# Pair 6's shared down projection in three fp32r passes, and two experts' down weights loaded a step later

**Trace summary.** The page is one execution under the profiler, slowest core; times in us unless marked ns, Lnnn a source line. Parts: engine busy times, 40 slices in busy tenths (PEclk is TensorE's granted clock), DMA queues, the critical chain, the costliest instruction groups (busy, mean ns, idle before and its releaser), DMA issues.

```text
span 570.9 us, 11864 instructions
## 1 busy us (share of the span) xinstructions
PE 548.1 (96%) x3888; PEld 458.5 (80%) x3888; DVE 419.4 (73%) x865; ACT 232.8 (41%) x411; POOL 321.5 (56%) x319
## 2 busy tenths in 40 slices
PE   7998989999999999999999899999999999999994
PEld 5776769779779779779778587888888888888883
DVE  5888986978977977977966687757855666666664
ACT  3434433364363363364353765133333233333331
POOL 0544493295296296297294283726666656566644
PEclk9999998999999999999999999999999999999998
DMA  7902205703707607706374623765676666665651
GB/s 256 306 9 75 75 0 42 220 0 43 218 1 151 218 3 150 218 4 157 126 273 172 221 91 111 241 206 173 195 169 163 211 190 195 189 197 182 193 176 37
DMA packets 46506, 83.55 MB, mean 146 GB/s; under 512 B 11585, under 2 KB 30529, under 8 KB 46433
## 3 DMA queue, kind: packets, MB, share of 16 engines
q1 hardware_dynamic: 38736, 64.27, 39.1%
q0 software_dynamic: 6048, 15.39, 8.9%
q10 hardware_dynamic: 1664, 3.15, 1.5%
HBM read 60.85 MB, written 22.34 MB: 146 GB/s over the span
## 4 chain that ended last, share of the span: by engine, by line
PE 77%; DVE 7%; issue 4%; POOL 4%; DMA 4%; ACT 1%; POOLq 0%; DVEq 0%; ACTq 0%
PE duo L1588 44%; PE duo L1965 8%; PE duo L1810 6%; PE duo L1644 5%; DMA out_rows<-of,seat 4%; PE duo L1666 4%; PE duo L1975 2%; PE duo L1854 1%; PE duo L1814 1%; PE duo L1748 1%; PE duo L1800 1%; POOL turned L901 1%; POOL rstd L918 1%; PE duo L1790 1%; PE duo L1706 1%
## 5 line engine op out<-in xcount | busy, mean ns | idle before, releaser
L1588 PE MATMUL duo<-w_gu_hi,xsT 128*128 x312 | 107.4, 405 | 0.0
L1588 PE MATMUL duo<-x1T,wsgu 128*128 128x512 f32 x384 | 93.2, 395 | 0.0
L1588 PEld LDWEIGHTS duo<-x1T,wsgu 128*128 128x128 f32 x384 | 71.0, 188 | 15.3
L901 POOL TENSOR_TENSOR turned<-turned,swapped 128x1024 f32<-128x1024 f32 x16 | 38.4, 2423 | 67.5 <-DVE swapped L1094 67.5
L1032 POOL DMA_INDIRECT out_rows<-of,seat x39 | 39.6, 1016 | 59.7 <-DMA out_rows<-of,seat 42.4
L1588 PEld LDWEIGHTS duo<-w_gu_hi,xsT 128*128 128x128 f32 x312 | 58.7, 188 | 11.5
L1527 DVE SCALAR_TENSOR_TENSOR eh<-duo,seat,e_act 128x512 f32<-128x512 f32 x39 | 29.3, 751 | 45.5 <-PE duo L1588 45.5
L1588 PE MATMUL duo<-w_gu,xsT 128*128 x156 | 60.8, 390 | 0.0
L1103 DVE TENSOR_TENSOR sims<-duo,causal 128x512 f32<-128x512 f32 x64 | 41.2, 686 | 15.9 <-ACT sims L662 15.8
L1965 PE MATMUL duo<-w_dn,ehT 128*128 x156 | 47.2, 303 | 3.5 <-DVE ehT_lo L1535 3.5
L1023 POOL DMA_INDIRECT xz<-xz_d,seat x39 | 45.2, 1159 | 9.2 <-issue 8.3
(11 more groups left out here) (178 smaller groups left out, 1280.9 us busy)
## 6 DMA issues: line engine op xcount, KB each, us to landing
dn_rest<-dn_lo_d SPq DMA_DIRECT2D x39, 512.0 KB, 4.4
w_gu<-L_ffn_gate_up_proj SPq DMA_DIRECT2D x8, 1024.0 KB, 8.2
x_in<-x_t SPq DMA_DIRECT2D x8, 512.0 KB, 8.3
x_res<-L_attn_x SPq DMA_DIRECT2D x8, 512.0 KB, 4.3
dn_raw<-L_ffn_down_proj SPq DMA_DIRECT2D x8, 512.0 KB, 7.5
xz_d<-zs SPq DMA_DIRECT2D x8, 512.0 KB
dn_hi_d<-dn_top SPq DMA_DIRECT2D x8, 512.0 KB, 6.4
dn_lo_d<-dn_low SPq DMA_DIRECT2D x8, 512.0 KB, 6.4
```

The source lines that it names most:

```text
L901: nc.gpsimd.tensor_tensor(turned[:, g, :, :], turned[:, g, :, :], swapped[:, g, :, :], ALU.add)\
L1588: last = mm(out_, left(a, k), right(b, k), start=start and k == 0 and n == 0, stop=stop and k == kt - 1 and n == len(PASSES) - 1)
```

**Old kernel.**

- time, median of 3 runs: 569.64 us (569.25 to 569.81)
- the profiled execution: its own time, its span: 572.99 us, 570.9 us
- mean granted TensorE clock: 0.994 of full speed
- PE (TensorE matmul) busy: 548.1 us, 96% of the span
- DVE (VectorE) busy: 419.4 us, 73%
- POOL (GpSimd) busy: 321.5 us, 56%
- ACT (ScalarE) busy: 232.8 us, 41%

**Computes.**

```python
x = layernorm(x + attn(x))                      # 8 heads of 32, group norm, gate, output projection
def ffn(x):
    logits = x @ router_w.T                     # 8 experts, top 1
    scores = sigmoid(only the top logit kept, -inf elsewhere)
    xr = x * scores                             # for each expert
    gate, up = split(xr @ gate_up_proj)         # 256 -> 2 x 512
    routed = (up * silu(gate)) @ down_proj      # 512 -> 256, summed over the experts
    shared = silu(x @ shared_gate_w) * (x @ shared_up_w) @ shared_down_w
    return shared + routed
x = layernorm(x + ffn(x))
```

**Modification.** Pair 6's hidden activations are split like those of pairs 0 to 5: four more copies on ScalarE (`h_high`) and four more subtractions on VectorE (`h_low`), and its shared down projection takes three fp32r passes in the place of one fp32 product. Its low halves go into `hT_lo3` and `hT_lo4`, which lie where the staging buffers `dn_raw` and `dn_top` lay. The final down weights of experts 5 and 6 take the same place afterwards, so their loads move from step 7 to step 9, behind pair 6's shared down.

```diff
--- before.py
+++ after.py
@@ -153,8 +153,11 @@
 
             wsgu = p_sb("wsgu", [P, 2, 2, KT, FF], F32R)
             x_res = p_sb("x_res", [P, TILES, D])
-            dn_raw = p_sb("dn_raw", [P, FT * D])
-            dn_top = p_sb("dn_top", [P, FT * D], F32R)
+            with ExitStack() as parts:
+                dn_raw = tensors(parts)("dn_raw", [P, FT * D])
+                dn_top = tensors(parts)("dn_top", [P, FT * D], F32R)
+            hT_lo3 = p_sb("hT_lo3", [P, 2, TOK], F32R)
+            hT_lo4 = p_sb("hT_lo4", [P, 2, TOK], F32R)
             dn_low = p_sb("dn_low", [P, FT * D], F32R)
 
             wqk = p_sb("wqk", [P, 2, 2, KT, D], F32R)
@@ -414,11 +417,11 @@
 
         def h_parts(f):
 
-            return 0 <= f < PAIRS - 2
-
-        def hT_lo(j):
-
-            return (hT_lo1, hT_lo2)[j // 2][:, j % 2, :]
+            return 0 <= f < PAIRS - 1
+
+        def hT_lo(f, j):
+
+            return ((hT_lo3, hT_lo4) if f == PAIRS - 2 else (hT_lo1, hT_lo2))[j // 2][:, j % 2, :]
 
         def is_slot(s):
             return 0 <= s < SLOTS
@@ -533,6 +536,9 @@
                     gate_up_in(2)
                 if t == PAIRS + 1:
                     down_in(4)
+                    sp.wait_ge(sig.dn_ps, 2 * (PAIRS - 1))
+                    down_in(5)
+                    down_in(6)
                     sums_out(t - 3)
                 if t in PARTED and len(PARTED[t]) > 1:
                     down_parts_out(PARTED[t][0])
@@ -543,8 +549,6 @@
 
                     sp.wait_ge(sig.dn_top_out, 16 * EXPERTS)
                     sp.wait_ge(sig.dn_low_out, 16 * EXPERTS)
-                    down_in(5)
-                    down_in(6)
                     down_in(7)
 
             def sums_out(p):
@@ -704,7 +708,7 @@
             def shared_act(f, j):
                 act.wait_ge(sig.gu_ps, 2 * FT * f + 2 * j + 1)
                 act.wait_ge(sig.h_ok, at(FT * f + j - 1))
-                act.wait_ge(sig.h_rest, at(min(FT * f + j - 1, FT * (PAIRS - 2))))
+                act.wait_ge(sig.h_rest, at(min(FT * f + j - 1, FT * (PAIRS - 1))))
                 nc.scalar.activation(s_act[:, j % 2, :], duo[j % 2][:, 0, :], ACT.Silu).then_inc(sig.sact_ok, 1)
 
             def h_high(f, j):
@@ -1166,7 +1170,9 @@
 
                 if h_parts(f):
                     dve.wait_ge(sig.h_top, FT * f + j + 1)
-                    nc.vector.tensor_tensor(hT_lo(j), s_act[:, j % 2, :], f32(hT_hi[:, j, :]), ALU.subtract)\
+                    if f == PAIRS - 2:
+                        dve.wait_ge(sig.dn_top_out, 16 * EXPERTS)
+                    nc.vector.tensor_tensor(hT_lo(f, j), s_act[:, j % 2, :], f32(hT_hi[:, j, :]), ALU.subtract)\
                         .then_inc(sig.h_rest, 1)
 
             def shared_sum(p, i):
@@ -1469,10 +1475,13 @@
                         choose(f)
                         group_norm(a, [1])
                         shared_product(f, 1)
+                        h_low(f, 0)
                         go_on(f)
                         find_seats(f)
+                        h_low(f, 1)
                         gated(a)
                         shared_product(f, 2)
+                        h_low(f, 2)
                         for i in range(2):
                             output_sum(a, [i])
                             statistics(a, [2 * i, 2 * i + 1])
@@ -1806,7 +1815,7 @@
                     if h_parts(f):
                         for n in parts:
                             for m, (a, b) in enumerate(PASSES):
-                                left = hT_lo(n) if a else hT_hi[:, n, :]
+                                left = hT_lo(f, n) if a else hT_hi[:, n, :]
                                 last = mm(duo[2][:, q // 2, D * (q % 2):D * (q % 2 + 1)], left[:, q * P:(q + 1) * P],
                                           wsd_s[:, b, n, :], start=n + m == 0, stop=n == FT - 1 and m == len(PASSES) - 1)
                         return last
```

**Predicted.** TensorE looked like the bound but ran level with VectorE, whose program order sets the router's start. Delays of 1.4 + 1.4 = 2.8 us above 569.64 gave 572.4 us, range 570.9 to 573.6; slower by over 0.2% had chance 0.83.

**After the run.** The kernel now needs 0.65% more time.

The changed kernel took 573.03 to 575.79 us (median 573.49 of the three undisturbed of five executions; two others, disturbed, took 1355.22 and 3020.56 us and are left out). Beside the kernel before, at 569.25 us here, the ratio is 1.0065 (95% interval 1.0043 to 1.0087): 3.7 us slower, 2.4 to 5.0. A second comparison on another chip gave 1.0073 (1.0054 to 1.0093).

What follows compares the result with a forecast made beforehand.

Steps and rivals of the forecast that it cites:

- TensorE's 1.5 us turn into waiting: Pair 6's shared down: 48 one-pass products replace 32 pass records, 1.5 us less on TensorE, which becomes waiting before pair 7's router.
- The first two subtractions make the router 1.4 us late: On VectorE ahead of the gating product, whose end releases the output projection: about 2 x 0.69 = 1.4 us later.
- The third is hidden under the wait for the projection: VectorE's third added subtraction, between pair 7's group norm and layer norm, was taken to be covered by waiting for the output projection.
- The fourth costs its wait and its work, 0.70 + 0.69 = 1.4 us: VectorE's fourth subtraction waits for ScalarE's copy, putting 1.4 us ahead of slot plan, one expert's weight split and next low halves.
- ScalarE's last copy holds back the norm about as long: ScalarE's last rounding copy delays an expert copy and the norm behind it, about as long as the fourth subtraction's 1.4 us.
- The two down loads have time: The moved down weight loads of experts 5 and 6 are first read by the slots, so they have time.
- Nothing more behind the router: Behind pair 7's router the work follows TensorE and the slots; nothing was seen that gives the 2.8 us back.
- The predicted 2.8 us: Pair 7's router starts 1.4 + 1.4 = 2.8 us later, and the whole kernel takes 2.8 us more than 569.64.

**Why the prediction was right in direction and size, and where it was not.**

The main cause: the change puts four subtractions and a wait for ScalarE into VectorE's program on the way to pair 7's router, which starts 2.25 us later, while the time that TensorE saves is spent waiting. The rest of the loss, 1.0 to 1.1 us, is the end of the kernel, where a code load now meets a scatter that the last one waits for. Together 3.2 to 3.4 us, against 3.7 us (2.4 to 5.0) measured. Times after the anchor below count from the start of VectorE's split of expert 0's gate and up weights in step 8, ahead of all that the change adds.

- **TensorE's 1.5 us turn into waiting: right.** With a one-pass product of the high halves alone in the place of the three passes, and all other work of the change kept, the router started 25.94 us after the anchor, against 25.96 with the three passes and 23.71 before. In the changed kernel the output projection waits 1.63 us for VectorE and the router's weight load 1.47 us, where it was 0.41 and 0.54.
- **The first two subtractions make the router 1.4 us late: over-sized.** With the last of the four chunks left plain, where only the first three subtractions stand, the router was 0.86 us late. Two things are missing in 2 x 0.69 us. A subtraction's row is 0.69 us long, but the next instruction starts sooner: the second subtraction starts at 336.69 us and the gating product behind it at 337.30 us, 0.61 us later. So the projection was 1.21 us late and not 1.4. And in the kernel before VectorE idled 0.23 us before pair 6's last product, a gap that the change fills: this product starts 17.32 us after the anchor in the place of 16.43, 0.89 us late. The step that failed is reading the lengths of two rows as a delay, without the distance from start to start and without the gaps on the chain behind them.
- **The third is hidden under the wait for the projection: right.** With the first two chunks left plain, the third and fourth subtractions made the router 1.53 us late, 0.14 us more than the fourth alone.
- **The fourth costs its wait and its work, 0.70 + 0.69 = 1.4 us: right.** With the last chunk left plain the router started 1.39 us earlier than with all four split. The fourth subtraction follows its own product, has nothing to do while ScalarE copies, and stands ahead of the slot plan.
- **ScalarE's last copy holds back the norm about as long: right, but it isn't what ended last.** The norm's first row on ScalarE starts 20.36 us after the anchor in the place of 18.05, 2.31 us late. ScalarE's share of the normalised rows is ready at 350.74 us, though, and VectorE, without a gap since the fourth subtraction, begins their low halves only at 351.44 us.
- **The two down loads have time: right.** Moved alone they gave a ratio of 0.9982 (0.9964 to 1.0001).
- **Nothing more behind the router: wrong.** The prediction took the rest of the kernel as shifted whole. From the last slot's hidden product to the end, the kernel before took 11.40 us and the changed one 12.39 and 12.51 us in two traces, because the last scatter but one landed after 3.51 and 3.65 us in the place of 2.52. In both, three of its 48 packets began only when a 16 KB code load ended, 2.35 and 2.57 us after the scatter's issue. With TensorE's program made longer by 28 idle transposes, the router just as late and the load 6.9 us ahead of the scatter, the scatter landed in 2.51 us and the end took 11.42 us. The times agree: this kernel's ratio was 1.0036 (1.0016 to 1.0055), that with the one-pass product, whose scatter also landed in 2.51 us, 1.0022 (1.0005 to 1.0040), and the change's 1.0065 (1.0043 to 1.0087) and 1.0073 (1.0054 to 1.0093).

The predicted 2.8 us came near the total partly by luck: one term was 0.55 us too large and another, of 1.0 us, was missing.

The code loads of the queue q8 agree with the Trainium skill: its page "Runtime: NRT & Kernel Launch", section "Instruction fetch mechanics", says that an engine's code is refilled in blocks of 16 KiB by a DMA queue that its sequencer drives, at a cost that is mostly hidden. The page of the changed kernel counts 34 packets and 0.56 MB on q8, about 16 KB each (33 and 0.54 MB before); those of the other code queue, q14, are 25 and 0.20 MB, 8 KB each. Here one block was not hidden, since it met a transfer that the end waits for. The Trainium skill's "DMA: Bandwidth & Descriptors", section "Queues, rings and completion order", says that a DMA engine takes turns between its queues a whole packet at a time. The trace agrees: counted from the scatter's issue, the load's single packet was under way from 1.40 to 2.35 us, and the first late packet of the scatter began at 2.34 us.

What stays open: which engine's code the block holds, and whether the load falls into the scatter in the executions without a profile as it does in both with one. The times are too coarse to check the two parts of the loss one by one.

**What to carry to other kernels.**

A cheaper product on the busiest engine is worth nothing where that engine's next work waits for another one: look at the wait that ends last before the next dependent instruction, and at what the cheaper form adds to the engine named there. If a split is put in, its copy and its subtraction need other work between them; a subtraction right behind its own product waits for the whole copy, 0.70 us here. Take a delay from the distance between starts and not from the length of rows: rows of 0.69 us stood 0.61 us apart. And compare traces by distances from an anchor ahead of the change, stretch by stretch to the end of the kernel, so that a small loss at the tail is not taken for part of the main one.

**What the runs showed of the hardware that was not expected.**

A change of some dozens of instructions moves the places at which program code is loaded: 56 more in TensorE's program (28 transposes with their weight loads) moved a load of the queue q8 from 1.4 us after the issue of a scatter to 6.9 us ahead of it. Such a 16 KB load took 0.95 and 1.15 us in the two traces of the changed kernel, and three packets of the scatter began only when it had ended, so that the scatter landed 1.0 to 1.1 us later (3.51 and 3.65 us, against 2.51 or 2.52 in six traces without such a meeting). What counted was whether the load was still under way when the scatter's packets began, 1.64 us after the issue. Loads that began 0.3 us ahead of the issue (with the last chunk plain) and at it (with the one-pass product) had ended 0.88 and 1.24 us after it, and cost nothing.
